# Gated attention and a mixture of experts on one core: where shared-expert units stand among the routing steps, and memsets left out of the expert loop

## The chip, the core and the metric

The kernel runs on one core of a Trainium2 chip. Its time is the device time of one execution in microseconds. The kernel before was run three times: 259.37, 260.43 and 262.85 us, median 260.43 us. One further execution was recorded by the profiler; all rows below are from it.

## The reference, cut to what matters

```
# x: (64, 64, 128), so 4096 tokens of width 128
x = x + tanh(g_xattn[0]) * xattn(layernorm(x), ctx)   # per batch row: tril((ctx ctx^T)) applied to q, plus q
h = layernorm(x)
shared = silu(h @ shared_w1.T) @ shared_w2.T          # hidden width 512
top2, idx = top_k(h @ gate_w.T, 2)                    # 8 experts
gates = softmax(top2)                                 # of the two
selected = sum over the two: gate * (silu(h @ w1[e].T) @ w2[e].T)
x = x + tanh(g_ffn[0]) * (shared + selected)
```

Attention is done for every token, the shared expert for every token, and each token goes through two of the eight routed experts.

## The kernel before, in words

The 4096 tokens are 32 tiles of 128 tokens, taken in 8 groups of 4 tiles. The kernel writes out by hand what each engine does, in order, and sets waits on semaphores between engines.

**The routing loop.** Step s (0 to 7) of the loops on TensorE, ScalarE and VectorE finishes the normalised tokens of group s and finds the slots of its rows, while the attention of the groups s + 2 and s + 3 runs beside it. On TensorE a step holds, in program order: `transpose_n(s)` (turns the normalised tokens), `score(s+3)` (ctx times its transpose for a later group; it needs the bank that VectorE's `mask_scores` reads), `logits(s)` (needs ScalarE's copy of the transposed tokens, `nT`), `apply_scores(s+2)` (in odd steps at the step's start) and `positions(s)` (needs VectorE's `choose(s)`, which turns the logits into counts, `so_far`). VectorE's `place(s)` turns the positions into `slot`, the row of DRAM to which GpSimd scatters each token's row.

**The units of shared work.** The shared expert is cut into units, 8 a group: an even unit is an up projection (two recorded matmuls of 128x512, in `L907`), an odd one a down projection of one tile (eight recorded matmuls of 128x128, in `L915`). ScalarE applies silu to each up projection (`sT`) and copies each finished group out (`kT`). `UNTIL[s]` is the number of units that are done by the end of step s, and step s does `some = units_of(s)`. Of these, up to 3 in even steps and up to 7 in odd ones (3 in step 7) stand ahead of `positions(s)`, the others behind. The units that are left after step 7 follow at once, all but the last eight, which stand between the first blocks of the experts.

**The scatter.** GpSimd writes each token's row twice to `expert_rows` in DRAM by indirect DMA, one DMA for a tile and a choice. 48 of the 64 DMAs belong to the first part (`x_scattered[0]`); 12 of the rest follow in front of the expert loop, the last 4 inside it. After every second DMA of these stretches `pause()` clears a tile named `spacer` that nobody reads, and waits for it.

**The expert loop.** 71 blocks of 128 rows, each of one expert. SyncE loads the rows (`load_x`, in sets of four blocks, the first of two) and the weights (`load_w1`); it issues them one after another and starts on the rows when all 48 DMAs have landed. TensorE turns a set (`transpose_rows`), multiplies up (`up`, L987) and down (`down`, L1003); ScalarE applies silu and the gate; GpSimd scatters the result to `y_rows` (`scatter_y`, L473). The first 34 blocks (`FULL`) come in pairs of the same expert, and in these `pause()` is called after each second block. VectorE's table code (`tables_full`, `tables_rest`) stands ahead of its first `evacuate_xT`.

Of the kernel before, what the change touches and what calls it, by code (L numbers as in the profile page):

```python
# [5 lines left out]
def flamingo_gated_moe(nc, xP, ctxT, g_both, sw1T, sw2T, w1T, w2T, gateT, outP):  # L6
# [35 lines left out]
    FULL = 2 * PAIRS  # L42
# [18 lines left out]
    HELD = 12  # L61
    COMBINE_AT = FIRST_DONE + 3
    UNITS = 2 * HC
    UNTIL = (7, 14, 20, 27, 33, 40, 46, 52)


    sets = [range(max(0, a), min(USED, a + SET)) for a in range(FULL % SET - SET, USED, SET)]
# [20 lines left out]
    with stack:  # L88
# [158 lines left out]
        def at_least(eng, semaphore, value):  # L247
            if value > 0:
                eng.wait_ge(semaphore, value)
# [7 lines left out]
        def group(g):  # L257
            return slice(g * GW, (g + 1) * GW)

        def tile(g, t):  # L260
            return slice(g * GW + t * D, g * GW + (t + 1) * D)

        def in_range(g):
            return 0 <= g < GROUPS
# [10 lines left out]
        def units_of(step):  # L275
            return range(UNTIL[step - 1] if step else 0, UNTIL[step])

# [97 lines left out]
        def _(pool):  # L375
            step = [0]

            def chained(instruction):
                step[0] += 1
                instruction.then_inc(pool_steps, 1)  # L380
                pool.wait_ge(pool_steps, step[0])
# [57 lines left out]
            def scatter_x(g, t, k):  # L439
                i = g * G + t  # L440
                pool.indirect_dma_start(out=x_dram[:, :],  # L441
                                        out_offset=bass.IndirectOffsetOnAxis(ap=slot[:, i, k:k + 1], axis=0),
                                        in_=n[:, i, :], in_offset=None).then_inc(x_scattered[part_of(g, k)], 16)


            def pause():
                chained(pool.memset(spacer[:, :], 0.0))  # L447
# [22 lines left out]
            def scatter_y(b):  # L470
                j = b % Y_RING
                pool.wait_ge(y_done, b + 1)
                pool.indirect_dma_start(out=y_dram[:, :],  # L473
                                        out_offset=bass.IndirectOffsetOnAxis(ap=dest[:, b:b + 1], axis=0),
                                        in_=y[:, j], in_offset=None).then_inc(scattered[j], 16)

            for b in range(USED):
                scatter_y(b)
                if b % 4 == 3 and HELD + b // 4 < len(later):
                    g, t = later[HELD + b // 4]  # L480
                    scatter_x(g, t, 1)
                if b < FULL and b % 2 == 1:
                    pause()

        @block.scalar
        def _(act):
# [31 lines left out]
            def after_units(some):  # L518
                for u in some:
                    g, j = divmod(u, UNITS)  # L520
                    if j % 2 == 0 and in_range(g):
                        i = HC * g + j // 2
                        act.wait_ge(sup_psum, i + 1)
                        at_least(act, sdown_done, g - 1)
                        act.activation(sT[:, g % 2, j // 2], ps_sup[i % 2][:, :], ACT.Silu).then_inc(sT_done, 1)  # L525
                    if j == UNITS - 1 and in_range(g - 1):
                        act.wait_ge(sdown_done, g)
                        act.activation(shared[:, group(g - 1)], ps_so[(g - 1) % 2][:, :], ACT.Copy, scale=tanh_g[:, 1:2])\  # L528
                            .then_inc(shared_out, 1)
# [10 lines left out]
            for s in range(GROUPS):  # L540
# [16 lines left out]
                after_units(some[4:])  # L557
            after_units(range(UNTIL[-1], UNITS * GROUPS))

# [286 lines left out]
        def _(pe):  # L846
            def score(g):
                pe.wait_ge(ctx_in[load_of[g]], 16)
                if g == 0:
                    pe.wait_ge(consts_ready, 1)  # L850
                at_least(pe, scores_done, g)
                pe.matmul(ps_s[:, :], ident4[:, 0], ident4[:, :, :].rearrange("p t d -> p (t d)"), start=True, stop=False,
                          skip_group_check=True)
                for t in range(G):
                    k_t = kT[:, tile(g, t)]
                    last = pe.matmul(ps_s[:, t * P:(t + 1) * P], k_t, k_t, start=False, stop=(t == G - 1),  # L856
                                     skip_group_check=True)
                last.then_inc(s_psum, 1)

            def apply_scores(g):  # L860
                pe.wait_ge(scores_done, g + 1)
                at_least(pe, x1_done, g)
                for t in range(G):
                    pe.wait_ge(q_done, G * g + t + 1)
                    cols = slice(t * P, (t + 1) * P)
                    last = pe.matmul(ps_q[:, cols], scores[:, g % 2, cols], q[:, g % 2, cols], start=True, stop=True)  # L866
                last.then_inc(attn_psum, 1)

            def transpose_n(g):
                at_least(pe, nT_done, g)  # L870
                for t in range(G):
                    pe.wait_ge(n_done, G * g + t + 1)
                    last = pe.transpose(ps_n[:, t * P:(t + 1) * P], n[:, g * G + t, 0:D], ident[:, :])
                last.then_inc(nT_psum, 1)

            def logits(g):
                if g == 0:
                    pe.wait_ge(gT_in, 16)
                pe.wait_ge(nT_done, g + 1)
                at_least(pe, pos_read, g)  # L880
                for t in range(G):
                    last = pe.matmul(ps_logit[:, t * E:(t + 1) * E], nT[:, tile(g, t)], gT[:, :], start=True, stop=True)
                last.then_inc(logit_psum, 1)
# [10 lines left out]
            def counts():  # L894
                pe.wait_ge(pos_read, GROUPS)
                pe.matmul(ps_pos[:, 0:PARTS * E], ones[:, :], so_far[:, (GROUPS - 1) % 2, :, G], start=True, stop=True)\
                    .then_inc(count_psum, 1)

            def shared_units(some):
                for u in some:  # L900
                    g, j = divmod(u, UNITS)
                    if j % 2 == 0 and in_range(g):
                        i = HC * g + j // 2
                        if i == 0:
                            pe.wait_ge(sw_in, 32)
                        at_least(pe, sT_done, i - 1)
                        pe.matmul(ps_sup[i % 2][:, :], sw1[:, j // 2 * P:(j // 2 + 1) * P], nT[:, group(g)],  # L907
                                  start=True, stop=True).then_inc(sup_psum, 1)
                    if j % 2 == 1 and in_range(g - 1):
                        t = j // 2  # L910
                        cols = slice(t * P, (t + 1) * P)
                        pe.wait_ge(sT_done, HC * g)
                        at_least(pe, shared_out, g - 2)
                        for c in range(HC):
                            last = pe.matmul(ps_so[(g - 1) % 2][:, cols], sT[:, (g - 1) % 2, c, cols], sw2[:, c * D:(c + 1) * D],  # L915
                                             start=(c == 0), stop=(c == HC - 1))
                        if t == G - 1:
                            last.then_inc(sdown_done, 1)

            def keep_warm(times):  # L920
                for _ in range(times):
                    pe.matmul(ps_so[0][:, :], warm[:, 0:P], warm[:, :], start=True, stop=True)
# [11 lines left out]
            for s in range(GROUPS):  # L934
                some = units_of(s)
                if s % 2 == 1 and in_range(s + 2):
                    apply_scores(s + 2)
                transpose_n(s)
                if s == 0:
                    keep_warm(4)  # L940
                elif in_range(s + 3):
                    score(s + 3)
                else:
                    shared_units(some[:1])
                logits(s)
                if s == 0:
                    score(3)
                rest = some if in_range(s + 3) else some[1:]
                if s % 2 == 0 and in_range(s + 2):
                    apply_scores(s + 2)  # L950
                early = 7 if s % 2 == 1 and in_range(s + 2) else 3
                shared_units(rest[:early])
                positions(s)
                if s == GROUPS - 1:
                    shared_units(rest[early:early + 2])
                    counts()
                    shared_units(rest[early + 2:])
                else:
                    shared_units(rest[early:])
            shared_units(range(UNTIL[-1], UNITS * GROUPS))  # L960

# [103 lines left out]
```

## Time and profile before

| | us |
|---|---|
| runs shown, median (lowest to highest) | 260.43 (259.37 to 262.85) |
| the profiled execution | 259.59 |
| its span, first to last instruction | 257.8 |
| TensorE busy | 233.8 |
| GpSimd busy | 168.6 |
| ScalarE busy | 132.3 |
| VectorE busy | 120.8 |

The profiled execution lies 0.84 us below the median, inside the runs shown; 1.79 us of it lie outside the span. A busy TensorE is not TensorE at its peak, since the ends of matmuls are modelled, and a wait for several semaphores is put down to the one that came last.

### The profile page before, as it was taken

How to read it: one execution, taken by the hardware profiler on the slowest of the kernel's cores; microseconds unless marked ns; L12 is line 12 of the kernel's file. 1: busy time of each engine (PE TensorE's matmuls, PEld its weight loads, DVE VectorE, ACT ScalarE, POOL GpSimd, SP SyncE). 2: the span in 40 equal slices, each digit the busy share in tenths (PEclk: the TensorE clock that was granted, in tenths of full speed). 3: DMA queues.
4: the chain of work that ended last, by engine and by line, in shares of the span. 5: the costliest groups of instructions: out<-in, count | busy, mean ns of one | idle time of the engine just before them, and what ended most of it. 6: DMA issues, size and time to landing. Idle time of an engine off the chain costs nothing.

```text
span 257.8 us, 5945 instructions
## 1 busy us (share of the span) xinstructions
PE 233.8 (91%) x1663; PEld 204.7 (79%) x1668; DVE 120.8 (47%) x534; ACT 132.3 (51%) x295; POOL 168.6 (65%) x226
## 2 busy tenths in 40 slices
PE   8889979988999995989999999999999999999900
PEld 3647758858777773778999999999999999999900
DVE  3788886986876699240222221121111101156204
ACT  1573376475575342145555555655555565655600
POOL 4565687878788788878688776566454544546630
PEclk9995999999999999799999999999999999999965
DMA  5995111111111114677566665546677775799527
GB/s 168 321 426 215 38 42 48 42 52 45 43 52 44 53 62 125 158 202 211 152 173 183 188 208 155 152 139 193 200 228 227 207 208 162 250 293 359 206 68 288
DMA packets 30175, 42.46 MB, mean 165 GB/s; under 512 B 5200, under 2 KB 16208, under 8 KB 29888
## 3 DMA queue, kind: packets, MB, share of 16 engines
q1 hardware_dynamic: 25248, 32.56, 41.9%
q0 software_dynamic: 4320, 8.99, 10.0%
q10 hardware_dynamic: 576, 0.53, 0.6%
q8 instruction: 15, 0.25, 0.4%
q14 instruction: 16, 0.13, 0.2%
HBM read 29.97 MB, written 12.09 MB: 163 GB/s over the span
## 4 chain that ended last, share of the span: by engine, by line
PE 51%; POOL 19%; DVE 7%; issue 7%; SPq 6%; DMA 6%; ACT 2%; POOLq 0%; DVEq 0%; ACTq 0%
PE bank L1003 23%; PE bank L987 22%; POOL expert_rows L441 15%; POOL spacer L447 3%; PE bank L968 3%; DVE stats L602 2%; SPq L321 2%; SPq L319 2%; DMA nT<-y_rows 1%; DMA xres<-in_xP 1%; SPq L312 1%; DMA expert_rows<-n,slot 1%; PE bank L907 1%; PE bank L866 1%; PE bank L856 1%
## 5 line engine op out<-in xcount | busy, mean ns | idle before, releaser
L473 POOL DMA_INDIRECT y_rows<-y,dest x71 | 69.2, 975 | 47.4 <-ACT y L577 38.0
L441 POOL DMA_INDIRECT expert_rows<-n,slot x64 | 63.9, 999 | 23.0 <-issue 10.4
L987 PE MATMUL bank<-xT,w_ring 128*128 128x128 f32 (+1 forms) x432 | 75.7, 313 | 1.5 <-ACT kT L528 0.8
L1003 PE MATMUL bank<-w,hT 128*128 x568 | 74.5, 275 | 0.0
L1003 PEld LDWEIGHTS bank<-w,hT 128*128 128x128 f32 x568 | 71.3, 192 | 1.6
L987 PEld LDWEIGHTS bank<-xT,w_ring 128*128 128x128 f32 x432 | 60.4, 194 | 4.4 <-ACT kT L528 1.0
L571 ACT ACTIVATE hT<-bank 128x512 f32<-128x512 f32 x71 | 42.4, 598 | 41.6 <-PE bank L987 41.6
L814 DVE COPY xT<-bank 128x512 f32<-128x512 f32 (+2 forms) x19 | 12.5, 656 | 97.5 <-PE bank L968 97.5
L915 PEld LDWEIGHTS bank<-sw,sT 128*128 128x128 f32 x256 | 32.8, 192 | 11.1 <-issue 11.0
L577 ACT ACTIVATE y<-bank,gate 128x128 f32<-128x128 f32 x71 | 26.1, 368 | 21.2 <-PE bank L1003 20.8
L525 ACT ACTIVATE sT<-bank 128x512 f32<-128x512 f32 x32 | 18.9, 594 | 31.3 <-PE bank L907 31.3
L907 PE MATMUL bank<-nT,sw 128*128 128x512 f32 x64 | 33.9, 620 | 0.0
L915 PE MATMUL bank<-sw,sT 128*128 128x128 f32 x256 | 33.5, 276 | 0.0
L447 POOL MEMSET spacer<- 128x400 f32 x47 | 21.0, 448 | 0.0
L602 DVE BATCH_NORM_STATS2 stats<-xres 128x6 f32<-128x128 f32 x64 | 13.9, 280 | 3.0 <-DMA xres<-in_xP 2.7
L501 ACT ACTIVATE q<-xres,shift,rstd 128x128 f32<-128x128 f32 x32 | 13.1, 483 | 3.9 <-POOL shift L400 3.9
L511 ACT ACTIVATE n<-xres,shift,rstd 128x128 f32<-128x128 f32 x32 | 13.1, 481 | 3.5 <-POOL shift L400 3.2
L968 PE MATMUL bank<-ident,x_ring 128*128 128x128 f32 x71 | 11.3, 275 | 3.2 <-DMA x_ring<-expert_rows 3.2
L830 DVE TENSOR_TENSOR xres<-xres,nT 128x512 f32<-128x512 f32 x8 | 5.5, 692 | 13.2 <-DMA nT<-y_rows 13.0
L856 PE MATMUL bank<-kT 128*128 128x128 f32 x64 | 9.3, 293 | 2.6 <-DVE where L692 2.5
L968 PEld LDWEIGHTS bank<-ident,x_ring 128*128 128x128 f32 x71 | 8.5, 142 | 3.9 <-DMA x_ring<-expert_rows 3.8
L907 PEld LDWEIGHTS bank<-nT,sw 128*128 128x128 f32 x64 | 10.3, 201 | 1.6 <-issue 1.0
(123 smaller groups left out, 206.4 us busy)
## 6 DMA issues: line engine op xcount, KB each, us to landing
w_ring<-in_w1T SPq DMA_DIRECT2D x54, 256.0 KB, 3.3
x_ring<-expert_rows SPq DMA_DIRECT2D x71, 66.0 KB, 2.4
w<-in_w2T SPq DMA_DIRECT2D x2, 1024.0 KB, 12.5
kT<-y_rows SPq DMA_DIRECT2D x8, 256.0 KB, 6.6
nT<-y_rows SPq DMA_DIRECT2D x8, 256.0 KB, 4.3
out<-xres SPq DMA_DIRECT2D x8, 256.0 KB, 3.6
xres<-in_xP SPq DMA_DIRECT2D x3, 512.0 KB, 6.5
kT<-in_ctxT SPq DMA_DIRECT2D x3, 512.0 KB, 7.2
```

The source lines that it names most:

```text
L441: pool.indirect_dma_start(out=x_dram[:, :], out_offset=bass.IndirectOffsetOnAxis(ap=slot[:, i, k:k + 1], axis=0), in_=n[:, i, :], in_offse ...
L447: chained(pool.memset(spacer[:, :], 0.0))
L473: pool.indirect_dma_start(out=y_dram[:, :], out_offset=bass.IndirectOffsetOnAxis(ap=dest[:, b:b + 1], axis=0), in_=y[:, j], in_offset=None ...
L525: act.activation(sT[:, g % 2, j // 2], ps_sup[i % 2][:, :], ACT.Silu).then_inc(sT_done, 1)
L571: act.activation(hT[:, b % H_SLOTS], ps_up[b % UP_SLOTS][:, :], ACT.Silu).then_inc(hT_done, 1)
L577: act.activation(y[:, b % Y_RING], ps_y[b % Y_SLOTS][:, 0:D], ACT.Copy, scale=gate[:, b:b + 1]).then_inc(y_done, 1)
L602: dve.bn_stats(stats[:, which, g % 2, t, :], xres[:, tile(g, t)]).then_inc(part_done, 1)
L907: pe.matmul(ps_sup[i % 2][:, :], sw1[:, j // 2 * P:(j // 2 + 1) * P], nT[:, group(g)], start=True, stop=True).then_inc(sup_psum, 1)
L915: last = pe.matmul(ps_so[(g - 1) % 2][:, cols], sT[:, (g - 1) % 2, c, cols], sw2[:, c * D:(c + 1) * D], start=(c == 0), stop=(c == HC - 1))
L968: last = pe.transpose(ps_x[:, i * P:(i + 1) * P], x_ring[:, j, 0:D], ident[:, :])
L987: last = pe.matmul(ps_up[b % UP_SLOTS][:, j * width:(j + 1) * width], w1_ring[:, w % W_RING, c * P:(c + 1) * P], xT[:, s % X_SETS, i * P:i ...
L1003: last = pe.matmul(ps_y[b % Y_SLOTS][:, 0:D], hidden(b, c), w2[:, ds(at + c * D, D)], start=(c == 0), stop=(c == HC - 1))
```

## The change

Three things change in the order, and none in what is computed.

- In steps 2 to 5 two units of shared work, in steps 6 and 7 one, stand between `transpose_n(s)` and `logits(s)` (`AHEAD`). Before, `score(s+3)` stood there in steps 1 to 4, nothing in step 5 but one unit, and one unit in steps 6 and 7. `score(s+3)` now follows `logits(s)`, except in step 1.
- `UNTIL` gives steps 2 and 4 eight units in place of six; steps 3 and 5 keep seven, 6 and 7 six. So 56 units are done by the end of step 7 in place of 52, and 8 in place of 12 are left for the run behind it. ScalarE's order follows, since it walks through the same table.
- `pause()` is gone from the expert loop (17 calls). The 30 calls in the stretches before it stay.

```diff
-    UNTIL = (7, 14, 20, 27, 33, 40, 46, 52)
+    UNTIL = (7, 14, 22, 29, 37, 44, 50, 56)
+    AHEAD = (0, 0, 2, 2, 2, 2, 1, 1)
...
                     scatter_x(g, t, 1)
-                if b < FULL and b % 2 == 1:
-                    pause()
...
                 transpose_n(s)
                 if s == 0:
                     keep_warm(4)
-                elif in_range(s + 3):
+                elif s == 1:
                     score(s + 3)
-                else:
-                    shared_units(some[:1])
+                shared_units(some[:AHEAD[s]])
                 logits(s)
-                if s == 0:
-                    score(3)
-                rest = some if in_range(s + 3) else some[1:]
+                if s != 1 and in_range(s + 3):
+                    score(s + 3)
+                rest = some[AHEAD[s]:]
```

TensorE in step 2, before, from the transposition of group 2 to the positions (L873 transposition, L852 and L856 score, L882 logits, L866 attention, L907 and L915 units, L891 and L892 positions):

```order
L873 MATMUL bank<-ident,n 128x128 x4
L852 MATMUL bank<-ident 128x512
L856 MATMUL bank<-kT 128x128 x4
L882 MATMUL bank<-gT,nT 128x8 x4
L866 MATMUL bank<-q,scores 128x128 x4
L907 MATMUL bank<-nT,sw 128x512
L915 MATMUL bank<-sw,sT 128x128 x4
L907 MATMUL bank<-nT,sw 128x512
L891 MATMUL bank<-counted,before 128x32
L892 MATMUL bank<-so_far,ones 128x32
```

The same stretch of TensorE now (the lines of the changed file stand one lower):

```order
L872 MATMUL bank<-ident,n 128x128 x4
L906 MATMUL bank<-nT,sw 128x512
L914 MATMUL bank<-sw,sT 128x128 x4
L881 MATMUL bank<-gT,nT 128x8 x4
L851 MATMUL bank<-ident 128x512
L855 MATMUL bank<-kT 128x128 x4
L865 MATMUL bank<-q,scores 128x128 x4
L906 MATMUL bank<-nT,sw 128x512
L914 MATMUL bank<-sw,sT 128x128 x4
L906 MATMUL bank<-nT,sw 128x512
L890 MATMUL bank<-counted,before 128x32
L891 MATMUL bank<-so_far,ones 128x32
```

An up and a down unit moved in front of the logits, the score went behind them, and five units in place of three stand ahead of the positions.

GpSimd, before, from the last rows scattered in front of the expert loop into the loop:

```order
L441 DMA expert_rows<-n,slot 38016x132 x2
L447 MEMSET spacer 128x400
L473 DMA y_rows<-y,dest 10112x128 x2
L447 MEMSET spacer 128x400
L473 DMA y_rows<-y,dest 10112x128 x2
L441 DMA expert_rows<-n,slot 38016x132
L447 MEMSET spacer 128x400
```

GpSimd now, from the same place:

```order
L442 DMA expert_rows<-n,slot 38016x132 x2
L448 MEMSET spacer 128x400
L474 DMA y_rows<-y,dest 10112x128 x4
L442 DMA expert_rows<-n,slot 38016x132
L474 DMA y_rows<-y,dest 10112x128 x4
```

The last clearing ahead of the loop stays; inside the loop only DMAs are left.

## Rows read from the trace of the kernel before

**Rows 1.** The page's first line.

```profile
span 257.8 us, 5945 instructions
```

**Rows 2.** The chain that ended last: start us, us, what.

```profile
97.34 2.78 DMA expert_rows<-n,slot
...
119.69 2.02 DMA x_ring<-expert_rows
```

**Rows 3.** GpSimd in order of time: start us, us, instruction [idle before, releaser].

```profile
39.95 0.96 POOL L441 DMA_INDIRECT expert_rows<-n,slot  x1 [0.86 <-DVE slot L702]
...
51.76 0.96 POOL L441 DMA_INDIRECT expert_rows<-n,slot  x1 [0.28 <-POOL spacer L447]
...
93.11 0.97 POOL L441 DMA_INDIRECT expert_rows<-n,slot  x1 [0.28 <-POOL spacer L447]
...
117.76 0.97 POOL L473 DMA_INDIRECT y_rows<-y,dest  x1 [0.28 <-POOL spacer L447]
```

**Rows 4.** TensorE in order of time, routing loop to first expert blocks.

```profile
38.85 1.05 PE L856 MATMUL bank<-kT 128*128 128x128 f32 x8 [1.08 <-DVE where L692]
...
41.53 1.02 PE L907 MATMUL bank<-nT,sw 128*128 128x512 f32 x2
...
43.28 1.02 PE L907 MATMUL bank<-nT,sw 128*128 128x512 f32 x2
...
55.51 1.02 PE L907 MATMUL bank<-nT,sw 128*128 128x512 f32 x2
56.60 0.19 PE L891 MATMUL bank<-counted,before 128*128 128x32 bf16 x1
...
58.71 1.05 PE L856 MATMUL bank<-kT 128*128 128x128 f32 x8 [1.38 <-DVE where L692]
...
99.09 1.05 PE L915 MATMUL bank<-sw,sT 128*128 128x128 f32 x8
102.44 0.33 PE L968 MATMUL bank<-ident,x_ring 128*128 128x128 f32 x1 [2.30 <-DMA x_ring<-expert_rows]
...
104.08 3.49 PE L987 MATMUL bank<-xT,w_ring 128*128 128x256 f32 x8 [0.52 <-DVE xT L814]
...
121.76 0.33 PE L968 MATMUL bank<-ident,x_ring 128*128 128x128 f32 x1 [0.45 <-DMA x_ring<-expert_rows]
```

**Rows 5.** VectorE in order of time: logits, slots, residual, tables, first expert rows.

```profile
40.74 0.39 DVE L661 MAX8 top<-bank 128x8 f32<-128x8 f32 x4 [1.57 <-PE bank L882]
...
46.88 0.22 DVE L702 TENSOR_REDUCE slot<-placed 128x8 int32<-128x64 f32 x1
...
60.59 0.39 DVE L661 MAX8 top<-bank 128x8 f32<-128x8 f32 x4 [1.58 <-PE bank L882]
...
67.95 0.75 DVE L645 SCALAR_TENSOR_TENSOR xres<-bank,tanh_g,xres 128x512 f32<-128x512 f32 x1 [0.48 <-PE bank L866]
...
88.63 0.19 DVE L704 TENSOR_REDUCE slot<-placed 128x4 int32<-128x32 f32 x1
...
103.42 0.17 DVE L737 TENSOR_SCALAR weight_at<-expert_of 1x37 int32<-1x37 f32 x1
103.61 0.42 DVE L814 COPY xT<-bank 128x256 f32<-128x256 f32 x1
```

**Rows 6.** Busy time by stretch: stretch, length, engines (instructions), granted TensorE clock, DMA.

```profile
18.40:25.20 6.80, 6.80 (x27) 5.68 (x27) 5.36 (x26) 2.85 (x8) 4.04 (x12) 0.50 0.60 237
...
103.70:107.20 3.50, 3.12 (x8) 2.52 (x9) 1.24 (x5) 0.60 (x1) 2.70 (x4) 0.51 0.63 148
```

**Rows 7.** The same view of the expert loop, TensorE alone.

```profile
122.00:172.00 50.00, 49.88 (x344) 1.00 0.60 170
172.00:245.00 73.00, 73.00 (x656) 1.00 0.74 227
```

**Rows 8.** GpSimd's waits from 116 us on: us in total, times, longest.

```profile
POOL y_rows L473 <- ACT y L577: 38.0, 50, 1.3
```

**Rows 9.** The page's group of clearings: count | busy us, mean ns | idle before.

```profile
L447 POOL MEMSET spacer<- 128x400 f32 x47 | 21.0, 448 | 0.0
```

## The prediction

> **What bounds the kernel now.** I read the chain that ended last first, then each engine in order of time at the points where the chain changes hands. The span is 257.8 us [rows 1]. It falls into four stretches with different limits.
>
> Up to about 40 us the chain goes through the attention and the routing of the first two groups. From there it is GpSimd alone. Its scatters follow one another without waiting for slots: eight of them take 51.76 - 39.95 = 11.81 us, 1.48 us each, and the last of the first part starts at 97.34 us [rows 2, 3]. The one wait for slots that shows is the 0.86 us ahead of 39.95 us, for group 1.
>
> Next comes SyncE. The last scatter has landed 2.78 us after 97.34 us, at 100.12 us; then SyncE issues row and weight loads one after another until, at 119.69 us, the last of set 3 goes out, and it lands 2.02 us later [rows 2]. TensorE was free for it 0.45 us before it starts at 121.76 us, that is at 121.31 us [rows 4]. So two paths meet here 0.45 us apart, and SyncE's is the later one.
>
> From 122 us to 245 us TensorE is the limit: it is busy 49.88 of 50 us and 73.00 of 73 us [rows 7]. What follows is the drain. A change helps only if it makes GpSimd's scatters end earlier, SyncE's loads go faster, or TensorE's expert work shorter. It hurts if TensorE reaches set 3 more than 0.45 us later.
>
> **The clearings.** Seventeen memsets of 448 ns are 7.6 us of GpSimd [rows 9]. They lie in the paired blocks, from the first scatter of a result at 117.76 us on [rows 3]. That start doesn't move, since the clearings ahead of the loop stay. In the loop GpSimd waits 38.0 us, in 50 waits, for ScalarE's `y` [rows 8], which is paced by TensorE, and TensorE hardly idles [rows 7]. So the cover is TensorE's own work and I take 0. If the cover were gone and GpSimd set the pace, it would be worth up to 7.6 us. On the other side, results can now be scattered closer together just after 117.76 us, beside set 3's loads; the nearest row for what a late load costs is the 0.45 us wait for set 3 [rows 4]. After block 34 the loop has had no clearings all along, and TensorE is busy throughout there [rows 7], so I lean to 0.
>
> **Steps 0 and 1** keep their order, units and waits, so group 1's slots come as before, and GpSimd starts its unbroken run at 39.95 us as before [rows 3].
>
> **Steps 2 and 4.** The score that stood ahead of the logits waited 1.08 us in step 2 and 1.38 us in step 4 [rows 4]. The rows name VectorE's `where`; by the code it is the masking of the score before, which stands just ahead of that on VectorE. VectorE then waited 1.57 and 1.58 us for the logits [rows 5]. Now an up and a down unit run in that place. Such a pair takes 43.28 - 41.53 = 1.75 us [rows 4]. It covers the whole wait, but both steps have also been given these two units on top. TensorE's step 2 therefore gets 1.75 - 1.08 = 0.67 us longer, step 4 1.75 - 1.38 = 0.37 us. In between, at the positions of step 3, TensorE was done with its last up unit at about 55.51 + 0.88 = 56.39 us (half a pair) and started at 56.60 us, 0.21 us later [rows 4]. VectorE's side of it comes no later than before, so that wait goes. Sum at the end of step 4: 0.67 - 0.21 + 0.37 = 0.83 us late; I take 0.8. The ends are 1.04 us, where step 3's wait remains as long as it was, and 0, where the units fit into small gaps that no wait names.
>
> The score is later in its step now, and behind it stand `apply_scores` and, on VectorE, the masking and the residual. VectorE comes to them after its own `choose`, about 3 us after it sees the logits, so the score has time. The exception is `residual(7)` at 67.95 us: VectorE already waited 0.48 us for TensorE there [rows 5]. TensorE's 0.8 us arrive in full at this place. The order in steps 5 to 7 is nearly as before (score is no longer involved, one or two units precede the logits), so VectorE stays 0.8 us late to the end of its tables.
>
> **Who has room for 0.8 us.** GpSimd has: group 2's slots are there at 46.88 + 0.22 = 47.10 us and used at 51.76 us, 4.66 us of room; group 7's at 88.82 us for 93.11 us, 4.29 us [rows 3, 5]. The scatters end when they ended, and so SyncE's chain starts when it started. VectorE's tables have no room: they end at 103.42 + 0.17 = 103.59 us and the first copy of expert rows starts 0.02 us later [rows 5]. So that copy, and `up(0)` behind it at 104.08 us [rows 4], come 0.8 us later.
>
> **The run of shared units.** Four units fewer are left behind step 7, two pairs, 3.5 us. TensorE's shared work ended at 99.09 + 1.05 = 100.14 us and now ends at 100.14 + 0.8 - 3.5 = 97.4 us. The first expert rows can't be turned before 102.44 us, since they hang on the scatters; the idle time ahead of them grows from 2.3 to 5.0 us [rows 4]. So the 2.7 us that TensorE gains go into that wait.
>
> **The clock.** TensorE was granted 1.2 GHz in place of 2.4 GHz (0.51) from 103.7 to 107.2 us, after near-idle time from 100.14 us on, and `up(0)` and `up(1)` took 3.49 us in it [rows 4, 6]. The longer idle time will not avoid this. The nearest row is this very place, which has the same dense work behind it, so I take the same slow stretch and a price of 0. The other slow stretch of the trace, 18.4 to 25.2 us, lasted 6.8 us although TensorE was busy all through [rows 6]. If the stretch here lasted as long, 3.3 us more of TensorE's work would go at half speed, 1.65 us lost. Below zero would need the drop to vanish, for which a longer idle time gives no reason.
>
> The Trainium skill, "TensorE: Matmul & The Clock Gate", section "HAM oscillation — how this bites in real kernels", advises against letting TensorE idle while it waits for a DMA, since the work behind such a wait starts throttled. The rows at 103.7 us agree, with 0.51. By that rule the change is unfavourable, since it takes filler work out of just this gap; the result would be the first rival's below.
>
> **Sum.** TensorE is free for set 3 at 121.31 + 0.8 = 122.1 us, where the rows land for a start at 121.76 us. The limit passes from SyncE to TensorE, 0.35 us later. The expert loop and the drain are unchanged. Span 258.15 us; the profiled execution had 259.59 us, so 259.9 us for one like it. It stood 0.84 us below the median of the runs shown; added to the median, the forecast is **260.8 us**. This says that the change does fill the waits in the routing loop, but that the time goes into the gap ahead of the experts. About 2% of the time (5.2 us) is what a measurement of this kernel can tell from no change, so I expect none to be told.
>
> **Rivals.**
> - Slower, the clock stays down longer. Place: `up(0)` to the last shared units, from 104 us. Price 1.65 us on top of the 0.35, 262.4 us. It decides as soon as TensorE reaches set 3 after 121.76 us; the forecast has used that room up already. For it: the stretch of 6.8 us, the longer idle time. Against: the 3.5 us measured at the same place. Chance 0.20.
> - Slower, results scattered without clearings crowd the loads of rows in the paired blocks. If each of the six sets from set 3 to block 34 loses 0.45 us, that is 2.7 us, 263.5 us with the 0.35. Against: the unspaced blocks behind 172 us. Chance 0.09.
> - Faster, TensorE's earlier end is passed on: 260.4 - 2.7 = 257.7 us. It would need the expert rows earlier. Against: they hang on GpSimd's scatters, which the change leaves alone before 117 us. Chance 0.07.
> - Faster by the clearings: 260.4 - 7.6 = 252.8 us, if GpSimd paced the paired blocks. The 38.0 us of waiting speak against it. Chance 0.02.
> - That leaves 0.62 for the forecast.
>
> **Range.** The forecast's own bounds are 260.4 (no delay at set 3) to 261.0 us (1.04 in place of 0.8). The first rival takes it to 262.4 us, and the runs shown spread by 1.1 us below and 2.4 us above their median, which a median of a few runs shares in part. I take 258.8 to 263.2 us. Faster by over 2% needs the fourth rival or a large part of it: 0.03. Slower by over 2% needs the second and more: 0.05. The rest, 0.92, is within 2%.
>
> **What would show it.** In the profile after, no wait for a score in steps 2 and 4; two units ahead of the logits there; GpSimd's scatters unbroken with the last of the first part near 97 us; TensorE idle for about 5 us ahead of 102 us; tables that end near 104.4 us; a stretch of half clock of about 3.5 us; the loop's first full pace near 122.5 us; no `spacer` after 117 us and GpSimd's waits for `y` longer by about as much. I am wrong if the scatters end at another time, if the clock is down much longer or not at all, or if TensorE idles in the paired blocks.

## The result, and the profile after

| | before | changed |
|---|---|---|
| median of 32 runs each, on the same chips (lowest to highest), us | 260.97 (258.54 to 264.27) | 261.59 (260.16 to 264.0) |
| the profiled execution, us | 259.59 | 262.51 |

The ratio is 1.0052, 95% interval 1.0029 to 1.0074: the changed kernel is slower, by 0.5% or about 1.4 us, far below 2%. This ratio, like all below, leaves out runs more than 1.5% above the fastest of their kernel (seven of the 32 before, none of the changed kernel's); the medians in the table are of all runs and differ by only 0.62 us or 0.24%, so about half of the 1.4 us hangs on this choice. The forecast, 260.8 us against 260.43 us, was a ratio of 1.0014. The two profiled executions stand on opposite sides of their medians (1.38 us below, 0.92 us above), so the 2.9 us between them overstate the change, and each difference of rows below has to be held against the ratios of the experiments.

The page first: span [rows 1], shares of the chain that ended last by engine, and the clearings [rows 9].

```profile
span 260.8 us, 5911 instructions
...
PE 71%; DVE 18%; ACT 4%; issue 2%; DMA 2%; POOL 1%; SPq 0%; POOLq 0%; DVEq 0%; ACTq 0%
...
L448 POOL MEMSET spacer<- 128x400 f32 x30 | 13.5, 449 | 0.0
```

The chain hardly touches GpSimd (1%, before 19%) or DMAs (2%, before 6%). It had been GpSimd's and then SyncE's up to 122 us [rows 2, 3]; now it runs through TensorE and VectorE. Seventeen clearings are gone. GpSimd in order of time, against [rows 3]:

```profile
39.94 0.97 POOL L442 DMA_INDIRECT expert_rows<-n,slot  x1 [0.85 <-DVE slot L701]
...
97.34 0.96 POOL L442 DMA_INDIRECT expert_rows<-n,slot  x1 [0.30 <-issue]
```

Its run of scatters begins and ends as before, to 0.01 us. Its waits over the whole span (total, times, longest), against [rows 8]:

```profile
POOL y_rows L474 <- ACT y L576: 53.3, 59, 3.8
```

The waits for `y` grew by 15.3 us, by more than the 7.6 us that the clearings had taken. TensorE in order of time, against [rows 4]:

```profile
37.04 0.19 PE L890 MATMUL bank<-counted,before 128*128 128x32 bf16 x1 [3.21 <-DVE so_far L678]
...
37.69 1.92 PE L906 MATMUL bank<-nT,sw 128*128 128x512 f32 x2
39.40 1.79 PE L914 MATMUL bank<-sw,sT 128*128 128x128 f32 x8
41.02 0.96 PE L881 MATMUL bank<-gT,nT 128*128 128x8 f32 x8
...
92.31 0.18 PE L895 MATMUL bank<-so_far,ones 128*128 128x16 bf16 x1
...
98.54 1.05 PE L914 MATMUL bank<-sw,sT 128*128 128x128 f32 x8
103.46 0.87 PE L966 MATMUL bank<-ident,x_ring 128*128 128x128 f32 x2 [3.87 <-DMA x_ring<-expert_rows]
...
106.93 3.78 PE L985 MATMUL bank<-xT,w_ring 128*128 128x256 f32 x8 [2.60 <-DVE xT L813]
...
115.08 0.60 PE L966 MATMUL bank<-ident,x_ring 128*128 128x128 f32 x4
...
124.91 0.60 PE L966 MATMUL bank<-ident,x_ring 128*128 128x128 f32 x4
```

The counts of the last group (L895) come at 92.31 us, the first block's `up(0)` at 106.93 us in place of 104.08 us [rows 4], and set 3 is turned without a wait at 124.91 us. No score waits in steps 2 and 4 any more. Ahead of `up(0)` stand two waits: 3.87 us for the rows, then 2.60 us for VectorE. VectorE, against [rows 5]:

```profile
71.02 0.75 DVE L644 SCALAR_TENSOR_TENSOR xres<-bank,tanh_g,xres 128x512 f32<-128x512 f32 x1 [1.44 <-PE bank L865]
...
106.37 0.17 DVE L736 TENSOR_SCALAR weight_at<-expert_of 1x37 int32<-1x37 f32 x1
106.47 0.40 DVE L813 COPY xT<-bank 128x256 f32<-128x256 f32 x1
```

`residual(7)` waits 1.44 us for TensorE (0.48 us before), and the tables end at 106.54 us, 2.95 us later, with the copy right behind them. Windows, against [rows 6, 7]:

```profile
18.40:25.20 6.80, 6.78 (x37) 4.39 (x38) 5.84 (x29) 5.13 (x12) 4.04 (x12) 1.00 0.58 233
37.40:41.00 3.60, 3.60 (x14) 2.57 (x13) 1.62 (x6) 3.60 (x9) 2.37 (x3) 0.53 0.12 40
...
102.60:112.40 9.80, 6.34 (x19) 5.12 (x20) 5.11 (x11) 1.20 (x2) 8.05 (x10) 0.50 0.65 164
...
126.00:172.00 46.00, 46.00 (x323) 1.00 0.58 162
```

Two slow stretches differ. In the front half the slow stretch was at 18.4 us [rows 6]; here that stretch is at full clock and one at 0.53 follows TensorE's 3.21 us wait, so that the two units newly ahead of `logits(2)` take 1.92 and 1.79 us. At the experts' start half clock holds for 9.8 us in place of 3.5 us. In the loop TensorE is busy throughout, as in [rows 7].

### The profile page after: what moved, and what is told of

It reads as the page before. It is cut to its first block, busy times and chain, and to the rows that moved or that the text cites. A ratio compares the mean times of both kernels' runs of the same rounds, so it can differ in the third digit from the quotient of the medians.

```text
span 260.8 us, 5911 instructions
## 1 busy us (share of the span) xinstructions
PE 234.0 (90%) x1663; PEld 204.9 (79%) x1668; DVE 121.8 (47%) x534; ACT 132.4 (51%) x295; POOL 160.6 (62%) x209
## 4 chain that ended last, share of the span: by engine, by line
PE 71%; DVE 18%; ACT 4%; issue 2%; DMA 2%; POOL 1%; SPq 0%; POOLq 0%; DVEq 0%; ACTq 0%
PE bank L985 25%; PE bank L1001 24%; PE bank L914 7%; PE bank L906 5%; DVE stats L601 3%; PE bank L966 3%; PE bank L921 2%; PE bank L881 2%; ACT n L510 2%; DMA nT<-y_rows 1%; DVE xres L644 1%; PE bank L855 1%; DVE mv L604 1%; ACT q L500 1%; PE bank L865 1%
## 5 line engine op out<-in xcount | busy, mean ns | idle before, releaser
L474 POOL DMA_INDIRECT y_rows<-y,dest x71 | 68.7, 968 | 58.3 <-ACT y L576 53.3
L813 DVE COPY xT<-bank 128x512 f32<-128x512 f32 (+2 forms) x19 | 12.5, 655 | 97.4 <-PE bank L966 97.4
L914 PEld LDWEIGHTS bank<-sw,sT 128*128 128x128 f32 x256 | 34.6, 202 | 10.8 <-issue 10.1
L914 PE MATMUL bank<-sw,sT 128*128 128x128 f32 x256 | 35.3, 286 | 0.0
L448 POOL MEMSET spacer<- 128x400 f32 x30 | 13.5, 449 | 0.0
L881 PEld LDWEIGHTS bank<-gT,nT 128*128 128x128 f32 x64 | 7.9, 192 | 3.8 <-ACT nT L515 2.0
```

The costliest lines, as they stand in the source:

```text
L474: pool.indirect_dma_start(out=y_dram[:, :], out_offset=bass.IndirectOffsetOnAxis(ap=dest[:, b:b + 1], axis=0), in_=y[:, j], in_offset=None ...
```

## The experiments

Theory at first: the loss is the late start of the experts, made of the tables' delay and of the clock. Rivals: the clearings, or a cost of the new order as such. All kernels compute the same result; 20 or 6 matmuls of zeros that some add are read by nobody. Ratios are to the kernel before, in five rounds.

### The clearings alone

```diff
-                if b < FULL and b % 2 == 1:
-                    pause()
```

This is the kernel before without them; the counterpart below is the changed kernel with them put back.

> The kernel before without the 17 clearings of the expert loop, all else as before. Theory 1 (VectorE's tables come later, because of the units in steps 2 to 4, and hold up the first expert blocks) and theory 2 (TensorE is idle longer ahead of the experts, and its clock stays down longer) both say no effect: ratio 1.000 within 0.002. Theory 3 (without clearings the scattered results crowd the loads of rows) says the whole effect, 1.005.

> The changed order of units, with the 17 clearings put back. Theories 1 and 2: ratio 1.005, as with the whole change. Theory 3: 1.000.

Measured: 1.0015 (0.9982 to 1.0049) without the clearings, 1.0037 (1.0008 to 1.0065) with the new order and units alone. So the clearings show no effect that an interval of a third of a per cent either way could tell, and the order with its units carries the loss. The trace without the clearings is worth reading for another reason, TensorE in order of time:

```profile
91.94 0.18 PE L894 MATMUL bank<-so_far,ones 128*128 128x16 bf16 x1
...
106.54 3.08 PE L985 MATMUL bank<-xT,w_ring 128*128 128x256 f32 x8 [2.65 <-DVE xT L812]
...
113.61 0.60 PE L966 MATMUL bank<-ident,x_ring 128*128 128x128 f32 x4
```

and three rows of the kernel before that stand beside them and beside 104.08 us [rows 4]:

```profile
37.04 0.19 PE L891 MATMUL bank<-counted,before 128*128 128x32 bf16 x1 [0.49 <-DVE so_far L679]
...
89.36 0.18 PE L896 MATMUL bank<-so_far,ones 128*128 128x16 bf16 x1
...
110.98 0.60 PE L968 MATMUL bank<-ident,x_ring 128*128 128x128 f32 x4
```

With the order and units of before, the counts came at 91.94 us here and at 89.36 us there, and the tables held up `up(0)` by 2.65 us here. So a single pair of traces doesn't give the change's delay.

### Is it the tables? Is it the clock?

The first copy of expert rows is pulled into the second table's code, just behind `expert_of`, the one table that the rows need; nothing else of VectorE's code changes.

```diff
                 chained(dve.tensor_reduce(expert_of[:, lo:hi], as_table(steps), AX, ALU.add))
+                if between:
+                    between()
...
-                look_up(FULL, USED, SEGMENTS)
+                look_up(FULL, USED, SEGMENTS, lambda: evacuate_xT(0))
```

The other edit fills TensorE's wait for the first expert rows:

```diff
             shared_units(range(UNTIL[-1], UNITS * GROUPS))
+            for _ in range(20):
+                pe.matmul(ps_n[:, :], warm[:, 0:P], warm[:, :], start=True, stop=True)
```

> The changed kernel, but VectorE copies the first set of expert rows in the midst of its second table, before the last four instructions of it, and not behind it. Theory 1: the first expert blocks start about 2 us earlier than with the change, near 104.5 us where the tables are late, so the loss goes or turns: ratio 0.997 to 1.001 against the kernel before. Theory 2: the idle time and the clock hardly change: 1.003 to 1.005.

> The changed kernel with 20 matmuls of zeros (about 4.3 us at full clock) on TensorE between the last shared unit and the first expert rows; nobody reads their result. Theory 2: the clock stays up, the first expert blocks take 1.7 us in place of 3.5 us, and the loss goes: ratio 0.998 to 1.000. Theory 1: the tables are as late as before, so the first blocks start as late; only what they gain at full clock comes back, ratio 1.000 to 1.004.

> The changed kernel with both mends, the early copy of the first set of expert rows and the 20 matmuls of zeros ahead of the experts. If late tables and a low clock each bear a part of the loss, both come back: 0.993 to 0.998. If they are the same loss seen twice, it is no better than the better of the two alone: 0.999 to 1.001.

> The kernel before, but VectorE copies the first set of expert rows in the midst of its second table. If late tables hold up the first blocks in the kernel before too, in the executions in which the front half's clock falls late: 0.993 to 0.998. If they do so only after the change: 1.000 within 0.002.

Measured: 1.0014 (0.9984 to 1.0043) with the early copy, 0.9991 (0.9960 to 1.0023) with the zeros, 0.9990 (0.9956 to 1.0024) with both. The kernel before with the early copy: 0.9958 (0.9932 to 0.9984). The early copy's 1.0014 lies between its two forecasts. TensorE with the early copy:

```profile
104.66 3.78 PE L988 MATMUL bank<-xT,w_ring 128*128 128x256 f32 x8 [0.59 <-DVE xT L727]
```

and with the zeros, TensorE and then the window:

```profile
106.56 2.00 PE L987 MATMUL bank<-xT,w_ring 128*128 128x256 f32 x8 [2.56 <-DVE xT L813]
...
111.96 0.60 PE L968 MATMUL bank<-ident,x_ring 128*128 128x128 f32 x4
```

```profile
102.60:112.40 9.80, 7.23 (x51) 6.05 (x49) 4.77 (x10) 1.44 (x3) 7.75 (x11) 1.00 0.65 165
```

The early copy takes `up(0)` from 106.93 to 104.66 us. The zeros leave it late, but the clock is at 1.00 and the stretch from `up(0)` to set 1 takes 5.40 us in place of 8.15 us. Going by the middles, each edit brings the changed kernel most of the way back (the intervals with the early copy overlap those without); by the ratios both together give no more than the zeros alone. The trace with both shows a reason:

```profile
109.64 0.60 PE L971 MATMUL bank<-ident,x_ring 128*128 128x128 f32 x4
...
120.93 0.33 PE L971 MATMUL bank<-ident,x_ring 128*128 128x128 f32 x1 [0.40 <-DMA x_ring<-expert_rows]
```

Set 1 is turned 2.3 us earlier than with either edit alone (111.97 and 111.96 us), but at set 3 TensorE waits for SyncE's loads again, as in [rows 4], and at set 4 (128.49 us, against 129.26 and 129.25 us) 0.8 us of the lead is left. By the medians both together are faster (259.18 us, against 260.80 and 260.45 us), so that they add nothing isn't shown.

That the kernel before gains by the early copy suggests that its tables are late too in many executions, which the one trace of it (103.59 us, [rows 5]) hid. It also means that the early copy doesn't cure the change's own loss: it gains about 0.4% in either kernel, and between the two kernels that have it the ratio is still 1.0014 / 0.9958, about 1.0056. The zeros were not run in the kernel before, whose first blocks ran at half clock as well [rows 6]; so it isn't shown either that they cure what the change did.

The Trainium skill, "TensorE: Matmul & The Clock Gate", section "HAM oscillation — how this bites in real kernels", tells of a kernel whose TensorE waits for a DMA after each short burst of matmuls and starts the next one throttled. The two traces here agree, with 0.50 behind the wait and 1.00 with the wait filled; the ratios are 1.0052 and 0.9991.

### Order and units apart

The changed kernel with the old numbers of units, and the kernel before with the new ones:

```diff
-    UNTIL = (7, 14, 22, 29, 37, 44, 50, 56)
+    UNTIL = (7, 14, 20, 27, 33, 40, 46, 52)
```

```diff
-    UNTIL = (7, 14, 20, 27, 33, 40, 46, 52)
+    UNTIL = (7, 14, 22, 29, 37, 44, 50, 56)
```

> The changed kernel with the old number of units in each step, so two units stand ahead of the logits in steps 2 to 5, but steps 2 and 4 hold six units and twelve are left behind step 7. Theory 1 (late tables through the extra units) and theory 2 (longer idle time) both let the loss go: ratio 0.997 to 1.001. If the two units ahead of the logits are the cause, whatever their number in the step, it stays at 1.003 to 1.005.

> The kernel before with the new number of units (eight in steps 2 and 4, eight left behind step 7), the old places of score, logits and units, and with the clearings. Theory 1: the waits for the score stay and two pairs of units come on top, so TensorE and then the tables are later than with the change: ratio 1.006 to 1.010. Theory 2: the idle time ahead of the experts is about as long as with the change: 1.003 to 1.005.

Measured: the new order with the old numbers 0.9949 (0.9913 to 0.9985), the old order with the new numbers 1.0115 (1.0055 to 1.0175), from six runs. Both lie outside the ranges expected, with more gain and more loss. The rival that the order itself costs falls: it gains half a per cent, and the additional units cost about one.

Where, shows in two traces that reach `positions(1)` at the same time and run at full clock from there to the counts. TensorE with the new order and old numbers; the rows are `positions(1)`, `positions(3)`, `logits(4)`, `logits(5)`, the counts and the first expert rows:

```profile
36.49 0.19 PE L890 MATMUL bank<-counted,before 128*128 128x32 bf16 x1 [1.87 <-DVE so_far L678]
...
56.02 0.19 PE L890 MATMUL bank<-counted,before 128*128 128x32 bf16 x1 [1.24 <-DVE so_far L678]
...
58.63 1.05 PE L881 MATMUL bank<-gT,nT 128*128 128x8 f32 x8
...
68.27 0.95 PE L881 MATMUL bank<-gT,nT 128*128 128x8 f32 x8
...
87.59 0.18 PE L895 MATMUL bank<-so_far,ones 128*128 128x16 bf16 x1
...
101.69 0.33 PE L966 MATMUL bank<-ident,x_ring 128*128 128x128 f32 x1 [3.32 <-DMA x_ring<-expert_rows]
```

The first five of these with the new numbers (the changed kernel with early copy and zeros, which act only behind the counts), and its `up(0)`:

```profile
36.48 0.19 PE L893 MATMUL bank<-counted,before 128*128 128x32 bf16 x1 [3.21 <-DVE so_far L678]
...
56.35 0.18 PE L893 MATMUL bank<-counted,before 128*128 128x32 bf16 x1
...
58.66 1.06 PE L884 MATMUL bank<-gT,nT 128*128 128x8 f32 x8
...
70.05 0.95 PE L884 MATMUL bank<-gT,nT 128*128 128x8 f32 x8
...
90.03 0.18 PE L898 MATMUL bank<-so_far,ones 128*128 128x16 bf16 x1
...
104.24 1.99 PE L990 MATMUL bank<-xT,w_ring 128*128 128x256 f32 x8 [0.58 <-DVE xT L727]
```

Step 2's pair is swallowed: the 1.24 us at `positions(3)` are gone, and `logits(4)` comes only 0.03 us later. Step 4's pair passes on whole: `logits(5)` comes 1.78 us later. By the counts it is 2.44 us; of the last 0.66 us the same two traces show 0.34 us by `positions(5)`, which waits 0.43 us for VectorE's counts with the new numbers, and the rest by `logits(7)`; why was not followed up. From `positions(1)` to the counts it takes 52.32 us before (89.36 - 37.04, also at full clock), 51.10 us with the new order, 53.55 us with the units too. The first difference, 1.22 us, is about what the waits give: 1.08 and 1.38 us gone [rows 4], 1.24 us new at `positions(3)`.

### One pair at a time

Eight units in step 2 alone, then in step 4 alone, both against the changed kernel. Both leave ten units for the gap ahead of the experts.

```diff
-    UNTIL = (7, 14, 22, 29, 37, 44, 50, 56)
+    UNTIL = (7, 14, 22, 29, 35, 42, 48, 54)
```

```diff
-    UNTIL = (7, 14, 22, 29, 37, 44, 50, 56)
+    UNTIL = (7, 14, 20, 27, 35, 42, 48, 54)
```

> The changed kernel with eight units in step 2 alone (step 4 has six again, ten are left behind step 7): the dose between the kernel with the old numbers (0.995) and the changed one (1.005 beside 16 rounds, 1.004 with the clearings). If each pair of units that is moved ahead costs alike: 0.998 to 1.002. If the whole cost sits in step 4 and what follows it: 0.994 to 0.997; if in step 2: 1.003 to 1.005.

> The other half of the dose: eight units in step 4 alone, step 2 has six again. If the wait at the positions of step 3 swallows what is added in step 2, and nothing swallows what is added in step 4: 1.002 to 1.006, most of the changed kernel's loss. If each pair costs alike: 0.995 to 1.000.

Measured: step 2's pair alone 0.9955 (0.9923 to 0.9988), step 4's alone 1.0025 (0.9985 to 1.0064). VectorE's `residual(7)`, then TensorE's counts, with step 2's pair alone:

```profile
69.52 0.75 DVE L644 SCALAR_TENSOR_TENSOR xres<-bank,tanh_g,xres 128x512 f32<-128x512 f32 x1
```

```profile
91.08 0.18 PE L895 MATMUL bank<-so_far,ones 128*128 128x16 bf16 x1
```

and the counts with step 4's alone:

```profile
92.39 0.18 PE L895 MATMUL bank<-so_far,ones 128*128 128x16 bf16 x1
```

All of these, and the changed kernel, have a slow stretch that begins between 37 and 38 us. Step 4's pair brings the counts to 92.39 us, as in the changed kernel (92.31 us); step 2's to 91.08 us, and `residual(7)` waits for nothing there. Since both kernels leave the same ten units, the length of the run behind step 7 alone doesn't explain the difference; the place of the pair does, as far as intervals that just touch can tell. Nor does the clock ahead of the experts order these times. The same window in three traces, with the old numbers, step 2's pair alone and step 4's pair alone:

```profile
100.00:115.00 15.00, 11.66 (x67) 10.22 (x68) 6.00 (x20) 3.56 (x7) 12.09 (x16) 0.89 0.67 177
100.00:115.00 15.00, 9.63 (x52) 7.96 (x51) 7.34 (x17) 2.57 (x4) 12.08 (x16) 0.77 0.62 167
100.00:115.00 15.00, 9.93 (x50) 8.56 (x49) 7.64 (x15) 2.48 (x4) 12.09 (x16) 0.77 0.68 192
```

Step 2's pair lowers the mean clock from 0.89 to 0.77 there, as step 4's does, and yet its ratio is that of the old numbers (0.9955 and 0.9949).

### Beyond both kernels

Two more kernels start from the new order with the old numbers and the early copy. One moves weight loads ahead of SyncE's wait for the scatters and adds six matmuls of zeros in the gap; the other drops every clearing.

```diff
+            load_w1(2)
+            load_w1(3)
             sp.wait_ge(x_scattered[0], 16 * PART_TILES[0])
...
-            load_w1(2)
-            load_w1(3)
```

```diff
                     scatter_x(g, t, k)
-                    if i % 2 == 1:
-                        pause()
...
                 scatter_x(g, t, 1)
-                if i % 2 == 1:
-                    pause()
```

> The changed kernel with the old number of units, the early copy of the first expert rows, two weight loads moved ahead of the first row loads on SyncE (1.7 us off its chain), and six matmuls of zeros ahead of the experts. If SyncE's loads and the clock are what still holds the start of the expert loop: 0.987 to 0.992. If not: 0.994 to 0.996 as without.

> The changed kernel with the old number of units, the early copy of the first expert rows, and no clearings anywhere, so GpSimd's scatters ahead of the expert loop follow one another at 1.27 us in place of 1.48 us. The last of the first part waits for group 7's slots then, and its rows land some 4 us earlier. If the scatters set the start of the expert loop: 0.980 to 0.988. If unspaced scatters get slower or slow VectorE's routing: 0.994 or above.

Measured: 1.0005 (0.9973 to 1.0037) for the first, and **0.9750 (0.9711 to 0.9789), 253.83 us**, for the second, which beats both kernels. The first lies between its two forecasts, the second gained more than forecast. In the first, the last scatter of the first part landed later, in the chain that ended last:

```profile
96.82 3.95 DMA expert_rows<-n,slot
```

against, with the loads at the old place (the new order with the old numbers),

```profile
96.89 2.27 DMA expert_rows<-n,slot
```

and 2.78 us in [rows 2]. TensorE's first expert rows there:

```profile
103.21 0.33 PE L971 MATMUL bank<-ident,x_ring 128*128 128x128 f32 x1 [3.60 <-DMA x_ring<-expert_rows]
```

They come 1.52 us later than at the old place of the loads (101.69 us), and the gain of the order is gone. The thought behind it, that the loads hold SyncE up ahead of the rows, got no support. That they make the scatter land late is the likely reading, not shown: the loads were not moved alone. TensorE with no clearings at all:

```profile
97.51 0.59 PE L965 MATMUL bank<-ident,x_ring 128*128 128x128 f32 x2
...
98.69 1.99 PE L984 MATMUL bank<-xT,w_ring 128*128 128x256 f32 x8 [0.59 <-DVE xT L723]
```

and GpSimd there:

```profile
51.20 0.96 POOL L442 DMA_INDIRECT expert_rows<-n,slot  x1 [0.30 <-issue]
...
86.50 0.96 POOL L442 DMA_INDIRECT expert_rows<-n,slot  x1 [2.12 <-DVE slot L699]
```

GpSimd is now early enough to wait for the slots (2.12 us), and `up(0)` starts 5.39 us earlier than in [rows 4] and at full clock; the span is 251.2 us, 6.6 us shorter than before [rows 1]. The new order had given 0.9949 and the early copy, on the kernel before, 0.9958. If both gains add up, which was not run, they make some 0.991; then the larger part of the 2.5% goes with the 30 clearings ahead of the loop; the change removed the 17 others.

## Why the prediction came out as it did, step by step

The measured 261.59 us lie in the stated range of 258.8 to 263.2 us. That range also held a gain, so the number says little for the mechanism: the forecast had the direction, the path and what the clearings do right, and two terms of its sum, the routing loop and the clock, too small.

- **Clearings, 0.** Right: 1.0015 with an interval on both sides of 1, and GpSimd's waits for `y` grew from 38.0 [rows 8] to 53.3 us. The second and the fourth rival (2.7 and 7.6 us) lie outside that interval.
- **Scatters unmoved, and so SyncE's chain.** Right for the scatters, to 0.01 us; slots for group 2 and later did not hold them up. Not quite for what hangs on them: SyncE issues the first row load at 100.99 us in place of 100.59 us, since the last scatter landed later, and the first rows are turned at 103.46 us in place of 102.44 us [rows 4]. The two weight loads ahead of them also went out later, at 98.12 us in place of 95.17 us; whether that is why was not tested.
- **The run of units ends earlier, and the time goes into the gap.** Right in kind: it ended at 99.59 us (forecast 97.4 us, since it also began later), and TensorE waited 3.87 us for the rows, then 2.60 us for VectorE. The third rival, that the earlier end is passed on, did not happen.
- **The limit passes from SyncE to TensorE at set 3.** Right: no wait at 124.91 us. The price was forecast at 0.35 us; by the ratio it is about 1.4 us.
- **The routing loop, 0.8 us late.** Here the size failed. In the traces that can be compared (52.32 and 53.55 us from `positions(1)` to the counts) it is 1.2 us, above the 1.04 us given as the end. The sum held the additional units of steps 2 and 4 against the waits of the old order, 1.08 and 1.38 us. But units that were there already cover those when they move in front of the logits; that is the order's gain (0.9949 with the old numbers). What an additional pair meets is the waits of the new order: for step 2's the 1.24 us at `positions(3)`, which swallow it (0.03 us at `logits(4)`), for step 4's none (1.78 us at `logits(5)`). The wait at `positions(3)` was forecast to go, and it does, but it was taken for 0.21 us.
- **The clock, 0.** Failed: half clock for 9.8 us in place of 3.5 us in the profiled execution, and not there alone. With twelve units left behind step 7, GpSimd's clearings ahead of the loop kept and no zeros, half clock lasts some 3.4 us there in all four traces (the kernel before, also without the loop's clearings or with the early copy, and the new order with the old numbers); with ten left, some 6.8 us in both; with eight, some 10.2 us in three and 6.8 us in the fourth, with the early copy. From `up(0)` to set 1's turning it took 8.15 us (115.08 - 106.93) against 6.90 us before (110.98 - 104.08), 1.25 us more, inside the end of 1.65 us. The first rival named this; the measured 1.4 us lie between the forecast and it. With the zeros the ratio is 0.9991, but they were not run in the kernel before.
- **What is not split.** Late tables and low clock both act on the same few microseconds, each edit against them gains in the changed kernel, the one that was run in the kernel before gains as much there, and with both of them SyncE's loads set the pace at set 3. The runs show which units make the loss, not how much of the 1.4 us goes through the tables and how much through the clock. And why the front half is slow at 18.4 us in one kernel and at 37.4 us in another, although the program up to `positions(1)` is the same, stays open. The wait just ahead doesn't decide it: at the same wait of 3.21 us the trace with both edits stays at 1.00 up to the counts, while the kernel before with the early copy falls to 0.50 at 60 us, behind a wait of 1.38 us. It moves much: the changed kernel needs 55.27 us (92.31 - 37.04) from `positions(1)` to the counts with the slow stretch, 53.55 us without it.

## What to carry to other kernels

When an edit moves work into waits and also adds work, cost the move first, read which waits are left in the moved order, and only then look for cover for the addition: the same wait can't pay twice. A pair of units is free only where the next consumer would still have waited, so give a filler to one step at a time and look at the first instruction that comes later. Try a cure in the kernel before as well: what gains as much there hasn't shown the cause. An engine that idles ahead of dense work can pay again in the clock, and where one trace puts a wait at zero (here VectorE's tables), a second trace of the same order may put it at 2.65 us.

## What the hardware showed that was not expected

- Most indirect DMAs ran at the same 0.96 us each with and without clearings between them, one every 1.26 us without (51.20 us and the next at 52.46 us) against 1.48 us with.
- Filling a wait of TensorE with matmuls that nobody reads was worth about 0.6% to the changed kernel (1.0052 against 0.9991), with 1.00 in place of 0.50 over 9.8 us.
- The last indirect scatter of the first part landed in 2.27 to 3.26 us in the five traces with two weight loads ahead of it in which it stands in the chain that ended last, and in 3.95 us in one with four; these loads were not moved alone.
